# Attention scores in 64-row halves, banks of twelve heads, and one straight pass over six streams

## The chip, the cores and the metric

The kernel runs on one core of a Trainium2 chip. The metric is device time in microseconds (us) from the first to the last instruction of a whole run, inputs and output in the chip's main memory (DRAM below). Engines in the profile: PE multiplies matrices (PEld is its weight load), DVE, ACT and POOL are the vector, scalar and general engines, SP issues DMAs. PSUM is the accumulator memory that PE writes, in banks of 512 columns of 4 bytes.

## The reference

A recommender network over 2048 rows. Each row has 13 dense and 26 looked-up features, F = 39, each an embedding of 64 numbers. They feed a sum, a dense network (2496-1024-512-256-1), and three attention layers whose result feeds a second such network. The change is in the attention layers:

```python
def _interact(x, wq, wv, wr):
    b, f, e = x.shape
    d = e // H                       # H = 8 heads, d = 8
    q = jnp.einsum('bfe,oe->bfo', x, wq).reshape(b, f, H, d)
    v = jnp.einsum('bfe,oe->bfo', x, wv).reshape(b, f, H, d)
    scores = jnp.einsum('bihd,bjhd->bhij', q, q) / d ** 0.5
    attn = jax.nn.softmax(scores, axis=-1)
    out = jnp.einsum('bhij,bjhd->bihd', attn, v).reshape(b, f, e)
    return jax.nn.relu(out + jnp.einsum('bfe,oe->bfo', x, wr))
...
for i in range(ATT_LAYERS):
    att = _interact(att, att_wq[i], att_wv[i], att_wr[i])
```

## The kernel before

Four stages follow one another: `dnn_stage` for the first network (it also gathers the rows into `x_dram`), `attention_stage`, `dnn_stage` for the second network, and `finish_stage`.

In `attention_stage` 24 samples (CHUNK: 8 groups of 3) through one layer make one **unit**. There are 5 streams of chunks. A step is 5 streams times 3 layers, 15 units, and 120 rows; 18 steps make 270 units. They run in `pass_chunks`, a straight piece of 9 steps (135 units) in a hardware loop of two turns. Each engine has its own written-out list; semaphores alone tie them together.

A unit has 8 **slots**, one for each group of 3 samples (3 x 39 = 117 rows). What happens to a slot:

- **Scores**, PE, L903: two matmuls into one PSUM bank of `psS`, one for each half of the heads. Weights are 117 columns of `q_bd`, 128 rows deep. What moves is 156 columns of `q_heads` (4 heads x 39). A matmul in f32 is two instructions in the profile.
- **Maximum**, DVE, L953: over 39 columns, for 8 heads, 312 columns in all.
- **Diagonal**, POOL, L996: writes minus the maximum onto a diagonal, `m_diag`, 312 columns.
- **Shift**, PE, L910: one matmul adds `m_diag` to the bank.
- **Exponential**, ACT, L1009: from the bank to `e_sb`.
- **Mix**, PE, L925: 8 matmuls (16 instructions), 32 weight columns and 39 moving ones, into `psO`. The 32 weight columns are 24 of values and 8 that sum the exponentials.

`psS` is a ring of 4 banks, so the scores of slot n wait for the exponential of slot n - 4. PE takes slots in pairs (PAIR = 2): scores of two slots, shifts of the two before, mixes of the two before those.

Once in a unit there are also, on PE, values (L742, 16 instructions, two 64-row halves in different banks of `psP`) and projection (L733, 4 instructions, again two 64-row halves), and for units of the first layer a transpose of the input (L725). All use `psP`, from which ACT copies: `spread` L763 three times, `act_copy_qr` L755 twice, `act_take` L750. DVE turns the mixed result (L770), inverts the sums (L773), normalizes (L777), turns back (L783), adds the residual (L787) and applies relu in two halves (L793), which gives the `x` of a later unit.

SP carries data through DRAM, in this order for each unit: `write_o` (L713), `read_q` (L704 three times, L708 four times), `read_o` (L719 twice), in five units of 15 also `store_out` (L691) and `load_xt` (L684), then `write_q` (L697 twice). Each can wait, and all behind it wait too.

Ahead of the loop a block (L636 to L675) loads constants and fills buffers, and a second block (L798 to L847) prepares the first units; `clear` resets semaphores between blocks.

Of the kernel before, what the change touches and what calls it, by code (L numbers as in the profile page):

```python
# [38 lines left out]
H = 8  # L39
D = 8  # L40
# [7 lines left out]
STREAMS = 5  # L48
STEP = STREAMS * CHUNK
ROUNDS = 9  # L50
# [506 lines left out]
def attention_stage(nc, sem, a, x_dram, att_dram, ident, clear, F, K0, STEPS):  # L557
# [11 lines left out]
    E_RING, V_RING, X_RING, Q_RING, RING = 6, 3, 3, 3, 4  # L569
# [3 lines left out]
    with ExitStack() as ctx:  # L573
# [16 lines left out]
        m = sb("m", [T, RING, H])  # L590
        m_diag = sb("m_diag", [T, RING, H, F], F32R)
        e_sb = sb("e_sb", [T, E_RING, H, F])
# [12 lines left out]
        zeros_ready = sem("lanes_set")  # L605
# [10 lines left out]
        q_in = sem("q_in")  # L616
# [15 lines left out]
        sems = xt_in + [x_turned, x_ready, out_ready, stored, qr_done, qr_copied, q_out, q_in, v_done, v_spread,  # L632
                        s_done, max_done, diag_ready, shifted, exp_done, mix_done, o_copied, recip_done, normed,
                        turned_back, o_out, o_in, res_added]

        with nc.Block() as block:  # L636
            @block.sync
            def _(sp):
                for dst, name in ((ones_raw, "ones_block"), (sum_columns, "sum_columns"), (is_sample, "is_sample"),
                                  (minus_diag, "minus_diag")):  # L640
                    sp.dma_start(dst[:], a[name]).then_inc(consts_in, 16)
                sp.dma_start(wqr[:].rearrange("p l n -> p (l n)"), a["att_wqr"]).then_inc(consts_in, 16)
                sp.dma_start(wv[:].rearrange("p l n -> p (l n)"), a["att_wv"]).then_inc(consts_in, 16)
                sp.wait_ge(zeros_ready, 1)
                for s in range(Q_RING):
                    sp.dma_start(q_dram[s, :, PACK].rearrange("r hf x -> r (hf x)"),
                                 q_heads[0][0:32, 0].rearrange("p hf x -> p (hf x)")).then_inc(zeros_stored, 16)
                sp.wait_ge(zeros_stored, 16 * Q_RING)

            @block.gpsimd  # L650
            def _(pool):
                for s in range(Q_RING):
                    nc.gpsimd.memset(q_heads[s][:], 0.0).then_inc(zeros_ready, 1)
                for t in (o_back, mixed, x_out, o_dense):
                    nc.gpsimd.memset(t[:], 0.0).then_inc(consts_ready, 1)

            @block.vector
            def _(dve):
                nc.vector.memset(psO[:], 1.0).then_inc(consts_ready, 1)
                nc.vector.memset(psS[:], 0.0).then_inc(consts_ready, 1)  # L660
                nc.vector.memset(m_diag[:].bitcast(F32), 0.0).then_inc(consts_ready, 1)
                for t in (e_sb, o_turned, o_normed):
                    nc.vector.memset(t[:], 1.0).then_inc(consts_ready, 1)
                for s in range(Q_RING):
                    nc.vector.memset(q_bd[s][:], 0.0).then_inc(consts_ready, 1)
                for s in range(STREAMS):
                    nc.vector.memset(qr[s][:], 0.0).then_inc(consts_ready, 1)
                nc.vector.memset(v_sb[:], 0.0).then_inc(v_done, 1)
                dve.wait_ge(consts_in, 96)
                nc.vector.tensor_copy(ones_block[:], ones_raw[:]).then_inc(consts_ready, 1)  # L670
                dve.wait_ge(v_done, 1)
                nc.vector.tensor_copy(
                    v_sb[:].rearrange("p r g h c -> p (r g h) c")[:, :, PACK * D:32],
                    sum_columns[0:T, :].unsqueeze(1).to_broadcast([T, V_RING * GROUPS * H, D])) \
                  .then_inc(consts_ready, 1)  # L675

        clear([consts_in, v_done])
# [22 lines left out]
        def read_q(sp, ring):  # L700

            lanes = q_dram[ring].rearrange("r s hf (g f) -> s r (hf g) f", f=F)
            for k in range(PACK):
                sp.dma_start(q_bd[ring][k:P:LANES, :, :, k, :].rearrange("p hf g f -> p (hf g) f"), lanes[k]) \  # L704
                  .then_inc(q_in, 16)
            heads = q_dram[ring].rearrange("(q d) s hf x -> q (d s) (hf x)", q=QUADS)
            for q in range(QUADS):
                sp.dma_start(q_heads[ring][32 * q:32 * q + 32, q, :, :].rearrange("p hf x -> p (hf x)"), heads[q]) \  # L708
                  .then_inc(q_in, 16)
# [87 lines left out]

        with nc.Block() as block:  # L798
            @block.sync
            def _(sp):  # L800
                for s in range(STREAMS):
                    load_xt(sp, s, s * CHUNK)
                for k in range(2):
                    sp.wait_ge(qr_copied, 2 * (k + 1))
                    write_q(sp, k, k)
                    if k == 0:
                        sp.wait_ge(q_out, Q_OUT)
                        read_q(sp, 0)
# [3 lines left out]
                sp.wait_ge(q_out, 2 * Q_OUT)  # L812
                sp.wait_ge(q_in, Q_IN)
                for s in range(STREAMS):
                    sp.wait_ge(xt_in[s], XT * (2 if s < 2 else 1))

            @block.tensor
            def _(pe):
                for s in range(2):
# [3 lines left out]
                    pe_turn(pe, s)  # L823
                pe.wait_ge(x_ready, 2)
                pe_project(pe, 0, 0)
                pe.wait_ge(qr_copied, 2)
                pe_values(pe, 0, 0)
                pe.wait_ge(v_spread, PACK)
                pe_project(pe, 1, 0)
                pe.wait_ge(xt_in[2], XT)  # L830
                pe.wait_ge(qr_copied, 4)
                pe_turn(pe, 2)

            @block.scalar
            def _(act):
# [3 lines left out]
                act.wait_ge(qr_done, 2)  # L839
                act_copy_qr(act, 0)  # L840
# [3 lines left out]
                act.wait_ge(qr_done, 4)  # L844
                act_copy_qr(act, 1)
# [3 lines left out]
        layer = lambda u: u // STREAMS % LAYERS  # L849
        is_out = lambda u: layer(u) == LAYERS - 1  # L850

        def pass_chunks(row, rounds):

            units = rounds * UNITS
            slots = GROUPS * units

            first = lambda u: layer(u) == 0
            turned = lambda u: sum(first(k + 3) for k in range(u + 1))
            outs = lambda u: sum(is_out(k - 3) for k in range(u + 1))
            loads = lambda s, u: sum(first(k + 2) and stream(k + 2) == s for k in range(u + 1))  # L860

            with nc.Block() as block:
                @block.sync
                def _(sp):
                    for u in range(units):

                        if u:
                            sp.wait_ge(turned_back, u)
                        write_o(sp, u % 3)
                        if u:  # L870
                            sp.wait_ge(q_out, Q_OUT * u)
                        read_q(sp, (u + 1) % Q_RING)
                        sp.wait_ge(o_out, O_OUT * (u + 1))
# [252 lines left out]
```

## Time and profile before

| | |
|---|---|
| median of 3 runs | 5020.49 us (5016.41 to 5033.36) |
| the profiled execution, its own time | 5000.05 us |
| its span, first to last instruction | 4998.2 us |
| mean granted TensorE clock | 0.974 of full |
| PE busy | 4332.6 us (87%) |
| DVE, POOL, ACT busy | 3018.8, 2497.1, 2076.8 us |
| DMA engines, mean over the span | 102 GB/s |
| attention: first to last score matmul | 909.8 to 4247.3 us |

Busy time is the union of an engine's instructions, and a matmul's record is longer than the time for which it holds the array, since matmuls overlap. So the rate of a burst is read from the starts of its neighbours, not from a mean duration. "idle before" is the time for which the engine had nothing to do ahead of an instruction, with what ended it.

### The profile page before, as it was taken

The page shows a single profiled execution, that of the slowest core. Times are in us where ns is not written, and L with a number is a line of the kernel's source. Part 1 is how long each engine was busy: PE and PEld are TensorE (multiplying, and loading weights), DVE is VectorE, ACT ScalarE, POOL GpSimd, SP SyncE. Part 2 cuts the span into 40 slices and gives each one's busy share as a digit, 9 for nine tenths or more (in the row PEclk, how much of TensorE's full clock was granted, in tenths as well). Part 3 has the DMA queues.
Part 4 walks back from the last instruction along what each step waited for, and adds up shares of the span by engine and source line. Part 5 has one row for each costly group of instructions (what it writes and reads, how often), then busy time and mean ns, then how long its engine had stood idle before and what let it go on. Part 6 is the DMA issues. An engine that isn't in the chain of part 4 may idle for free. (4 is left out here: it accounts for less than half of the span.)

```text
span 4998.2 us, 148935 instructions
## 1 busy us (share of the span) xinstructions
PE 4332.6 (87%) x60917; PEld 3575.1 (72%) x60917; DVE 3018.8 (60%) x4903; ACT 2076.8 (42%) x4284; POOL 2497.1 (50%) x2600
## 2 busy tenths in 40 slices
PE   0999998788888889888889888889889889799999
PEld 0898987566666666666667666667667666699898
DVE  1554554577677677677667677667667667333332
ACT  0333332344444444444444444444444444333333
POOL 5777771455555556555556556556556556000000
PEclk9999999899999999999999999999999999899999
DMA  5222211555555555554555555554555555410100
GB/s 177 56 43 54 55 42 20 110 125 124 129 126 123 128 127 123 126 127 121 129 118 122 130 127 124 126 127 119 126 128 121 125 131 121 152 41 20 41 20 1
DMA packets 943705, 510.38 MB, mean 102 GB/s; under 512 B 717138, under 2 KB 891874, under 8 KB 936594
## 3 DMA queue, kind: packets, MB, share of 16 engines
q1 hardware_dynamic: 926066, 474.67, 39.6%
q0 software_dynamic: 13728, 14.08, 2.2%
q10 hardware_dynamic: 3296, 13.12, 0.7%
q8 instruction: 424, 6.95, 0.6%
q14 instruction: 191, 1.56, 0.1%
HBM read 304.40 MB, written 197.21 MB: 100 GB/s over the span
## 5 line engine op out<-in xcount | busy, mean ns | idle before, releaser
L996 POOL TENSOR_TENSOR m_diag<-m,minus_diag 117x312 fp32r<-117x312 f32 x2160 | 1938.9, 908 | 1443.1 <-DVE m L953 1396.4
L903 PE MATMUL psS<-q_heads,q_bd 128*117 128x156 f32 x8640 | 1553.6, 314 | 169.7 <-DMA q_heads<-q_rows 65.9
L1009 ACT ACTIVATE e_sb<-psS 117x312 f32<-117x312 f32 x2160 | 917.0, 433 | 1780.3 <-PE psS L910 1780.3
L953 DVE TENSOR_REDUCE m<-psS 117x8 f32<-117x312 f32 x2160 | 997.8, 472 | 977.5 <-PE psS L903 960.4
L903 PEld LDWEIGHTS psS<-q_heads,q_bd 128*117 128x117 f32 x8640 | 1195.5, 181 | 512.9 <-issue 202.0
L910 PE MATMUL psS<-m_diag,ones_block 117*117 117x312 f32 x2160 | 672.0, 375 | 16.3 <-POOL m_diag L996 14.8
L763 ACT ACTIVATE v_sb<-psP,is_sample 117x512 f32<-117x512 f32 x813 | 558.7, 687 | 2.0 <-PE psP L742 2.0
L925 PEld LDWEIGHTS psO<-e_sb,v_sb 117*32 117x32 f32 x34560 | 401.2, 111 | 210.8 <-issue 158.4
L378 PE MATMUL dnn_ps<-dnn_xT,dnn_w_part 128*128 128x256 f32 (+1 forms) x3840 | 498.7, 291 | 53.7 <-PEq L91 53.7
L225 POOL DMA_INDIRECT dnn_x<-in_table,dnn_rows_now x325 | 450.9, 1387 | 185.3 <-issue 96.6
L925 PE MATMUL psO<-e_sb,v_sb 117*32 117x39 f32 x34560 | 531.1, 204 | 2.8 <-DVE o_turned L770 2.2
L378 PEld LDWEIGHTS dnn_ps<-dnn_xT,dnn_w_part 128*128 128x128 f32 (+1 forms) x3840 | 481.3, 197 | 70.4 <-issue 54.4
L378 PE MATMUL att_ps<-att_xT,att_w_part 128*128 128x256 f32 (+1 forms) x3840 | 495.5, 290 | 23.7 <-PEq L91 23.7
L378 PEld LDWEIGHTS att_ps<-att_xT,att_w_part 128*128 128x128 f32 (+1 forms) x3840 | 477.9, 195 | 40.5 <-issue 24.5
L910 PEld LDWEIGHTS psS<-m_diag,ones_block 117*117 117x117 f32 x2160 | 357.0, 183 | 81.6 <-POOL m_diag L996 81.4
L336 DVE TENSOR_TENSOR att_w_part<-att_w_sb,att_w_part 128x1280 fp32r<-128x1280 f32 x128 | 191.0, 1493 | 363.6 <-ACT att_w_part L333 363.6
L733 PE MATMUL psP<-x,wqr 64*128 64x468 f32 x1088 | 289.7, 603 | 92.7 <-ACT v_sb L763 91.2
L742 PE MATMUL psP<-wv,x 64*117 64x64 f32 x4336 | 286.1, 272 | 45.1 <-ACT x L750 43.8
L333 ACT ACTIVATE dnn_w_part<-dnn_w_sb 128x1280 fp32r<-128x1280 f32 x128 | 163.0, 1274 | 382.1 <-PE dnn_ps L378 382.1
L787 DVE TENSOR_TENSOR mixed<-o_dense,qr 64x936 f32<-64x936 f32 x270 | 307.6, 1139 | 18.4 <-DMA o_dense<-o_rows 10.0
L333 ACT ACTIVATE att_w_part<-att_w_sb 128x1280 fp32r<-128x1280 f32 x128 | 163.0, 1274 | 368.7 <-PE att_ps L378 348.8
L742 PEld LDWEIGHTS psP<-wv,x 64*117 64x117 f32 x4336 | 251.0, 182 | 64.0 <-issue 51.9
(78 smaller groups left out, 3258.3 us busy)
## 6 DMA issues: line engine op xcount, KB each, us to landing
q_heads<-q_rows SPq DMA_DIRECT2D x1084, 78.0 KB
o_rows<-o_back SPq DMA_DIRECT2D x270, 312.0 KB
q_rows<-qr SPq DMA_DIRECT2D x544, 117.0 KB
q_bd<-q_rows SPq DMA_DIRECT2D x813, 78.0 KB
o_dense<-o_rows SPq DMA_DIRECT2D x540, 117.0 KB
xt<-x_rows SPq DMA_DIRECT2D x194, 117.0 KB
att_rows<-x_out SPq DMA_DIRECT2D x180, 117.0 KB
x_rows<-dnn_x SPq DMA_DIRECT2D x16, 1248.0 KB, 4.6
```

What stands on the lines that cost most here:

```text
L225: nc.gpsimd.indirect_dma_start(out=x[:, q, (ND + n) * E:(ND + n + 1) * E], out_offset=None, in_=a["table"], in_offset=bass.IndirectOffsetO ...
L333: nc.scalar.activation(w_part[:, i % 2, HI], raw_piece(i), ACT.Copy).then_inc(w_hi, 1)
L378: last = nc.tensor.matmul(ps[:, t % 4, :], w_part[0:k, i % 2, wp, c - j * KH, :], xT[0:k, xp, c, :], start=(c == 0 and m == 0), stop=(c == ...
L742: last = nc.tensor.matmul(psP[0:T, half, g * E:(g + 1) * E], x[ring][rows, g].rearrange("p s f -> p (s f)"), wv[rows, layer, :], start=Tru ...
L763: nc.scalar.activation(dst, src, ACT.Copy, scale=is_sample[0:T, k:k + 1]).then_inc(v_spread, 1)
L787: nc.vector.tensor_tensor(flat(mixed), o_dense[E:P].rearrange("p s x -> p (s x)"), flat(qr[s]), ALU.add) \
L903: last = nc.tensor.matmul(psS[0:T, k % RING, hf * HC:(hf + 1) * HC], q_bd[u % Q_RING][:, hf, k % GROUPS].rearrange("p s f -> p (s f)"), q_ ...
L910: nc.tensor.matmul(psS[0:T, k % RING, 0:H * F], ones_block[0:T, 0:T], m_diag[:, k % RING].rearrange("p h f -> p (h f)"), start=False, stop ...
L925: last = nc.tensor.matmul(psO[32 * q:32 * q + 32, hf, mg * F:(mg + 1) * F], v_sb[:, mu % V_RING, mg, h, :], e_sb[:, k % E_RING, h, :], sta ...
L953: nc.vector.tensor_reduce(m[:, n % RING, :], psS[0:T, n % RING, 0:H * F].rearrange("p (h f) -> p h f", h=H), AX_X, ALU.max).then_inc(max_d ...
L996: nc.gpsimd.tensor_tensor(m_diag[:, n % RING], m[:, n % RING, :].unsqueeze(2).to_broadcast([T, H, F]), minus_diag[0:T, :].unsqueeze(1).to_ ...
L1009: nc.scalar.activation(e_sb[:, k % E_RING].rearrange("p h f -> p (h f)"), psS[0:T, k % RING, 0:H * F], ACT.Exp, scale=SCALE) \
```

## The change

The number of units is the same, 270: 6 streams, 18 units and 144 rows in a step, 15 steps. What changes:

- **Scores.** Each half of the heads of a group (a *part*: 117 rows, 4 heads, 156 columns) is formed by two matmuls instead of one, over rows 0 to 63 and 64 to 127 of `q_bd`, with the 78 columns of two heads each. The two write into different banks, b and b + 1. Three groups (six parts) fill a pair of banks: 468 columns in each, 12 heads.
- **Banks.** The chain of maximum, diagonal, shift and exponential runs once for each bank: 1440 times with 468 columns, where it ran 2160 times with 312. `psS` still has 4 banks, `e_sb` now 8 places. A unit is 16 parts, so 5 1/3 banks; three units are 8 pairs of banks. All scores of a pair wait for both banks' exponentials.
- **Order.** The work of a unit is placed by bank number (`values_at`, `turn_at`, `project_at`, `add_at`, `mixed_at`), not by slot. On ACT the three `spread` of a unit, and its two copies, now stand side by side.
- **Lead.** SP reads the q of unit u + 2 during unit u (before: u + 1), and the residual is added 4 units behind (before: 3). SP's order is read_o, store_out, load_xt, write_q, write_o, read_q.
- **One pass.** No hardware loop: the 270 units stand in one block.
- **Setup.** One block instead of two, with fewer buffers filled; two units' q are read ahead instead of one.

```diff
-STREAMS = 5
+STREAMS = 6
...
-    E_RING, V_RING, X_RING, Q_RING, RING = 6, 3, 3, 3, 4
+    E_RING, V_RING, X_RING, Q_RING, RING = 8, 3, 3, 3, 4
+    HALF = 3
+    LAG = STREAMS - 2
+    HEADS = HALF * QUADS
+    PARTS = HALVES * GROUPS
...
+        values_at = lambda u: PARTS * u // HALF // 2 * 2
+        turn_at = lambda u: (PARTS * u + 6) // HALF // 2 * 2
+        project_at = lambda u: (PARTS * u + 10) // HALF // 2 * 2
+        add_at = lambda u: -(-PARTS * u // HALF) + 1
+        mixed_at = lambda u: -(-(PARTS * (u + 1) + 2 * HALF) // (2 * HALF)) * 2 + 1
...
-                            for hf in range(HALVES):
-                                last = nc.tensor.matmul(psS[0:T, k % RING, hf * HC:(hf + 1) * HC],
-                                                        q_bd[u % Q_RING][:, hf, k % GROUPS].rearrange("p s f -> p (s f)"), q_heads[u % Q_RING][:, :, hf, cols],
-                                                        start=(hf == 0), stop=False, skip_group_check=True)
-                            last.then_inc(s_done, 1)
...
+                    if b >= RING:
+                        pe.wait_ge(exp_done, b - RING + 2)
+                    for j in range(2 * HALF):
+                        u, g, hf = (HALF * b + j) // PARTS, (HALF * b + j) % PARTS // HALVES, (HALF * b + j) % HALVES
+                        if u >= 2 and (HALF * b + j) % PARTS == 0:
+                            pe.wait_ge(q_in[u % 2], Q_IN * (u // 2))
+                        for r in range(2):
+                            rows = slice(64 * r, 64 * r + 64)
+                            last = nc.tensor.matmul(psS[0:T, (b + r) % RING, j * HC // 2:(j + 1) * HC // 2],
+                                                    q_bd[u % Q_RING][rows, hf, g].rearrange("p s f -> p (s f)"),
+                                                    q_heads[u % Q_RING][rows, 2 * r:2 * r + 2, hf, g * F:(g + 1) * F],
+                                                    start=(j == 0), stop=False, skip_group_check=True)
+                            if j == 2 * HALF - 1:
+                                last.then_inc(s_done, 1)
...
+                for b in range(0, banks, 2):
+                    scores(b)
+                    if b >= 2:
+                        shift(b - 2)
+                    if b >= 2:
+                        shift(b - 1)
...
-        with nc.Fori(0, STEPS // ROUNDS) as turn:
-            pass_chunks(turn * (ROUNDS * STEP), ROUNDS)
```

On PE, in the middle of the stage, the order before is this (from a unit's values on; `q_heads1` holds its q, `x2` the next unit's input, `x0` that of the one after):

```order
L742 MATMUL psP<-wv,x2 117x64 x8
L903 MATMUL psS<-q_heads1,q_bd1 117x156 x4
L910 MATMUL psS<-m_diag,ones_block 117x312 x2
L925 MATMUL psO<-e_sb,v_sb 32x39 x16
L903 MATMUL psS<-q_heads1,q_bd1 117x156 x4
L910 MATMUL psS<-m_diag,ones_block 117x312 x2
L925 MATMUL psO<-e_sb,v_sb 32x39 x16
L733 MATMUL psP<-x0,wqr 128x468 x2
L903 MATMUL psS<-q_heads1,q_bd1 117x156 x4
```

The same place in the changed kernel:

```order
L954 MATMUL psO<-e_sb,v_sb 32x39 x40
L704 MATMUL psP<-wv,x1 117x64 x8
L926 MATMUL psS<-q_heads0,q_bd0 117x78 x12
L935 MATMUL psS<-m_diag,ones_block 117x468 x2
L954 MATMUL psO<-e_sb,v_sb 32x39 x24
L695 MATMUL psP<-x2,wqr 128x468 x2
L926 MATMUL psS<-q_heads0,q_bd0 117x78 x8
L926 MATMUL psS<-q_heads1,q_bd1 117x78 x4
L935 MATMUL psS<-m_diag,ones_block 117x468 x2
L954 MATMUL psO<-e_sb,v_sb 32x39 x24
L704 MATMUL psP<-wv,x2 117x64 x8
```

A round of scores, shifts and mixes now covers three groups, and values and projection stand after one, two or no round between them. The number of mixes in a round varies, because a unit does not end with a pair of banks.

On DVE before, from the addition of the residual on:

```order
L787 TENSOR_TENSOR mixed<-o_dense,qr 64x936
L953 TENSOR_REDUCE m<-psS 117x8 x2
L793 TENSOR_SCALAR x_out<-mixed 64x468 x2
L953 TENSOR_REDUCE m<-psS 117x8 x2
L770 STREAM_TRANSPOSE o_turned<-psO 128x640
L953 TENSOR_REDUCE m<-psS 117x8
L773 RECIPROCAL recips<-o_turned 128x60
L953 TENSOR_REDUCE m<-psS 117x8
L777 TENSOR_TENSOR o_normed<-o_turned,recips 128x20x3x8
```

On DVE in the changed kernel, from the inversion of the sums on:

```order
L735 RECIPROCAL recips<-o_turned 128x60
L739 TENSOR_TENSOR o_normed<-o_turned,recips 128x20x3x8
L983 TENSOR_REDUCE m<-psS 117x12
L745 STREAM_TRANSPOSE o_back<-o_normed 128x640
L749 TENSOR_TENSOR mixed<-o_dense,qr 64x936
L983 TENSOR_REDUCE m<-psS 117x12
L755 TENSOR_SCALAR x<-mixed 64x468 x2
L983 TENSOR_REDUCE m<-psS 117x12
L732 STREAM_TRANSPOSE o_turned<-psO 128x640
```

The same six other operations stand between fewer maxima, so that two of them can follow one another between two maxima.

On SP before, one unit of those that store and load:

```order
L713 DMA o_rows<-o_back 256x1x312 [waits turned_back]
L704 DMA q_bd0<-q_rows 32x16x39 [waits q_out]
L704 DMA q_bd0<-q_rows 32x16x39 x2
L708 DMA q_heads0<-q_rows 32x624 x4
L719 DMA o_dense<-o_rows 32x3x312 [waits res_added,o_out]
```

On SP in the changed kernel:

```order
L659 DMA q_rows<-qr0 32x3x312 [waits qr_copied]
L659 DMA q_rows<-qr0 32x3x312
L675 DMA o_rows<-o_back 256x1x312 [waits o_out,turned_back]
L666 DMA q_bd0<-q_rows 32x16x39 [waits q_out]
L666 DMA q_bd0<-q_rows 32x16x39 x2
L670 DMA q_heads0<-q_rows 32x624 x4
L681 DMA o_dense<-o_rows 32x3x312 [waits o_out,res_added]
```

The wait for `q_out` ahead of `read_q` is now for the write just issued, of the same unit's q, as it already was before; what is new is that the values read are used one unit later.

## Rows read from the trace of the kernel before

**Rows 1.** The page: each engine's busy time, share of the span, instructions.
```profile
PE 4332.6 (87%) x60917; PEld 3575.1 (72%) x60917; DVE 3018.8 (60%) x4903; ACT 2076.8 (42%) x4284; POOL 2497.1 (50%) x2600
```

**Rows 2.** Busy time by stretch; mid-attention; then granted clock, DMA share, GB/s.
```profile
2000.00:3000.00 1000.00, 877.06 (x15202) 678.52 (x15202) 696.30 (x1205) 466.42 (x1074) 575.51 (x643) 0.98 0.55 125
```

**Rows 3.** All score matmuls: durations (ns), first and last start (us).
```profile
L903 PE MATMUL psS<-q_heads,q_bd x8640: 293/297/611, 909.8 to 4247.3; 128*117 128x156 f32 x197
```

**Rows 4.** Who waited for whom: engine, line, releaser; total us, times, longest.
```profile
PEld psS L903 <- ACT e_sb L1009: 179.0, 403, 0.6
```

**Rows 5.** Timeline of PE, one unit: start us, us, instruction group.
```profile
2503.07 1.04 PE L742 MATMUL psP<-wv,x 64*117 64x64 f32 x16
2504.04 1.34 PE L903 MATMUL psS<-q_heads,q_bd 128*117 128x156 f32 x8
2505.10 0.55 PE L910 MATMUL psS<-m_diag,ones_block 117*117 117x312 f32 x2
2505.58 0.49 PE L925 MATMUL psO<-e_sb,v_sb 117*32 117x39 f32 x32
2506.04 1.70 PE L903 MATMUL psS<-q_heads,q_bd 128*117 128x156 f32 x8
...
2509.07 1.06 PE L733 MATMUL psP<-x,wqr 64*128 64x468 f32 x4 [0.37 <-ACT v_sb L763]
2510.06 1.33 PE L903 MATMUL psS<-q_heads,q_bd 128*117 128x156 f32 x8
...
2514.73 1.04 PE L742 MATMUL psP<-wv,x 64*117 64x64 f32 x16
```

**Rows 6.** Timeline of PE, the same values, of a window ending at 2503.41 us.
```profile
2503.07 0.52 PE L742 MATMUL psP<-wv,x 64*117 64x64 f32 x6
```

**Rows 7.** Groups by line and form: count, busy us, mean ns; idle before.
```profile
L996 POOL TENSOR_TENSOR m_diag<-m,minus_diag 117x312 fp32r<-117x312 f32 x2160 | 1938.9, 908 | 1443.1 <-DVE m L953 1396.4 <-PE psS L910 5.3
L953 DVE TENSOR_REDUCE m<-psS 117x8 f32<-117x312 f32 x2160 | 997.8, 472 | 977.5 <-PE psS L903 960.4
L1009 ACT ACTIVATE e_sb<-psS 117x312 f32<-117x312 f32 x2160 | 917.0, 433 | 1780.3 <-PE psS L910 1780.3
L763 ACT ACTIVATE v_sb<-psP,is_sample 117x512 f32<-117x512 f32 x813 | 558.7, 687 | 2.0 <-PE psP L742 2.0
L787 DVE TENSOR_TENSOR mixed<-o_dense,qr 64x936 f32<-64x936 f32 x270 | 307.6, 1139 | 18.4 <-DMA o_dense<-o_rows 10.0
L777 DVE TENSOR_TENSOR o_normed<-o_turned,recips 128x480 f32<-128x480 f32 x270 | 282.8, 1047 | 0.0
L755 ACT ACTIVATE qr<-psP 128x468 f32<-128x468 f32 x544 | 276.1, 566 | 4.1 <-PE psP L733 4.1
L793 DVE TENSOR_SCALAR x<-mixed 64x468 f32<-64x468 f32 x360 | 218.4, 607 | 2.4
```

**Rows 8.** Timeline of POOL: one operation alone, two beside a DVE addition.
```profile
2505.44 0.80 POOL L996 TENSOR_TENSOR m_diag<-m,minus_diag 117x312 fp32r<-117x312 f32 x1 [0.88 <-DVE m L953]
...
2513.84 2.39 POOL L996 TENSOR_TENSOR m_diag<-m,minus_diag 117x312 fp32r<-117x312 f32 x2 [0.39 <-DVE m L953]
```

**Rows 9.** Timeline of SP's queue in a unit that stores and loads.
```profile
2562.02 0.57 SPq L713 DMA_DIRECT2D o_rows<-o_back  x1
2565.36 2.39 SPq L704 DMA_DIRECT2D q_bd<-q_rows  x3
...
2573.67 0.91 SPq L697 DMA_DIRECT2D q_rows<-qr  x2
```

**Rows 10.** Timeline, SP at the stage's start, then PE's first scores of each turn.
```profile
858.64 0.34 SPq L641 DMA_DIRECT2D ones_raw<-in_ones_block  x1
...
886.02 5.25 SPq L684 DMA_DIRECT2D xt<-x_rows  x10
...
909.81 2.40 PE L903 MATMUL psS<-q_heads,q_bd 128*117 128x156 f32 x8 [6.03 <-PEq L91]
...
2584.06 2.43 PE L903 MATMUL psS<-q_heads,q_bd 128*117 128x156 f32 x8 [9.89 <-issue]
```

More of the change, by code:

```diff
@@ L838, in _ @@
                     act_take(act, s)
-                act.wait_ge(qr_done, 2)
-                act_copy_qr(act, 0)
+                for s in range(2):
+                    act.wait_ge(qr_done, 2 * (s + 1))
+                    act_copy_qr(act, s)
+                act.wait_ge(consts_in, CONSTS)
                 act.wait_ge(v_done, 2)
@@ L849, in attention_stage @@
         layer = lambda u: u // STREAMS % LAYERS
+        step = lambda u: u // UNITS
+        first = lambda u: layer(u) == 0
         is_out = lambda u: layer(u) == LAYERS - 1
[L852 to L873, printed above, removed]
-                        sp.wait_ge(res_added, u + 1)
-                        read_o(sp, u % 3)
-                        if is_out(u - 3):
-                            sp.wait_ge(out_ready, outs(u))
-                            store_out(sp, row + ((u - 3) // UNITS) * STEP + stream(u - 3) * CHUNK + BEHIND)
-                        if first(u + 2):
-                            if turned(u - 1):
-                                sp.wait_ge(x_turned, turned(u - 1))
-                            load_xt(sp, stream(u + 2), row + ((u + 2) // UNITS + 1) * STEP + stream(u + 2) * CHUNK)
@@ new lines, in attention_stage, with at @@
+        units = STEPS * UNITS
+        banks = units * PARTS // HALF
+        added = units - LAG
+        values_at = lambda u: PARTS * u // HALF // 2 * 2
[3 more added lines that the diff above has]
+        mixed_at = lambda u: -(-(PARTS * (u + 1) + 2 * HALF) // (2 * HALF)) * 2 + 1
+        def at(b, when):
+            near = HALF * b // PARTS
+            return next((u for u in range(max(near - 3, 0), near + 2) if when(u) == b and u < units), None)
@@ new lines, in mixed_before, with mixes_due @@
+        def mixed_before(b):
+            done = -PARTS
+            for k in range(0, b, 2):
+                edge = (done // PARTS + 1) * PARTS
+                target = HALF * (k - 2)
+                done = edge if done < edge < target else target
+            return done
+        mixes = [mixed_before(b) for b in range(0, PARTS, 2)]
+        def mixes_due(b):
+            return mixes[b % PARTS // 2] + b // PARTS * HALF * PARTS
+        turned = lambda u: sum(first(k) for k in range(2, u + 1))
@@ new lines, in _ @@
+                    if u is not None and u + 1 < units:
+                        act.wait_ge(v_done, 2 * (u + 1))
+                        if u >= V_RING - 1:
+                            act.wait_ge(mix_done, PARTS * (u - V_RING + 2))
+                        for part in range(PACK):
+                            spread(act, (u + 1) % V_RING, part)
+                    u = at(b - 1, turn_at)
+                    if u is not None and u + 2 < units and first(u + 2):
+                        act.wait_ge(x_turned, turned(u + 2))
+                        act_take(act, (u + 2) % X_RING)
```

392 lines of the change are left out of this document (195 added, 197 removed).

## The prediction

> **What bounds the kernel now.** I read the page first, then the busy time of a stretch, then PE's timeline of one unit, and last the groups by line and SP's queue.
>
> PE is the busiest engine, at 87% of the span [rows 1]. The attention stage holds most of the time: its score matmuls reach from 909.8 to 4247.3 us [rows 3], which is 3337.5 us for 270 units, 12.36 us a unit. In mid-stage PE is busy 877 us of 1000 and DVE 696 [rows 2]. So a unit costs PE 10.8 us of busy time and DVE 8.6. The clock there is 0.98 of full, at its upper level nearly always, so it offers nothing.
>
> The reader should next see where a unit's time goes [rows 5]. From values to values it is 11.66 us (2503.07 to 2514.73). An unhindered round of scores, shifts and mixes takes 2.00 us (2504.04 to 2506.04): 1.06 for 8 score matmuls, 0.48 for two shifts, 0.46 for 32 mixes. Values add 0.97, projection 0.99. Four rounds and these two are 9.96 us of work. The other 1.70 us are stalls in the chain scores, maximum, diagonal, shift, exponential, scores of the bank's next use; the longest row of such waits of PE is for the exponential, 403 times, at most 0.6 us each [rows 4]. So PE's work sets the end together with a ring of four banks, and a saving on PE counts nearly whole where the ring keeps up.
>
> Not every unit is like this one. In a unit that stores and loads, SP's queue runs without a pause but for the DMA it waits for: from write_o at 2562.02 to the end of write_q at 2574.58 it is 12.56 us [rows 9], of which 3.3 are write_o and the wait for the q just written (2562.02 to 2565.36). With 180 plain units at 11.66 and the one pause of 9.89 us [rows 10], the 3337.5 us leave 13.6 for each of the 90 others: 12.56 of SP's queue, and about 1 us of waits between it and the engines.
>
> **The change, term by term.** First the score matmuls. Before, 8 take 1.06 us, so 133 ns each with 156 columns [rows 5]; with 78 the columns alone would take 66 ns. Values have the new form already: 64-row halves side by side, 117 weight columns, different banks, 64 moving columns. Their burst of 6 has a length of 0.52 us [rows 6] and that of 16 one of 1.04 [rows 5], so 5 more pairs take 0.52, or 104 ns for a pair of instructions, though each record is much longer. Two halves do run together, and the pair costs 104 ns for 64 columns. I take 104 for 78 columns too, since the projection's halves, with 468 columns, also run at the rate of their columns (four in 0.99 us [rows 5], where one after another at 133/156 ns a column they would be 1.60), so 78 columns stay hidden below the 104. Bounds: 66 ns if 104 were an artefact of short columns, 208 if the halves did not overlap here. Six parts in two banks are 24 instructions, 12 pairs, 1.25 us; before, six parts took 12 x 133 = 1.60. A unit saves 8/3 x 0.35 = 0.93 us.
>
> The Trainium skill ("TensorE: Matmul & The Clock Gate", section LDWEIGHTS) gives a weight load about P/1.2 ns, P being its columns, however few its rows. For 117 columns that is an estimate of 98 ns, and the trace agrees with its 104. The same skill ("TensorEngine Tiling (Array Packing)", Theoretical Speedup) promises up to 2x for 64 rows, which would be 66 ns; the rows speak against it here.
>
> A second thing speaks against the change. Values begun at 2503.07 are followed by scores at 2504.04, 0.97 us for 8 pairs that take 0.83 [rows 5, 6]: 0.14 us lie between 64-row and 128-row work. Scores and shifts were of one kind before; now each round has this gap between them, and the shift's weights are loaded in the open (0.10, the pair's price). The skill's tiling page, Key Properties, says that a change of mode drains the engine, as this gap shows. Against it, the gap between values or projection and scores goes.
>
> So a new round costs 2.00 - 1.06 + 1.25 for scores, + 0.24 for the gap, + 0.15 for 16 more mixes (32 in 0.46 with gaps, some 0.29 without), + 0.13 for half as many more shift columns: 2.71 us for three groups, against 3.00. A unit has 8/3 rounds, 7.23, values 0.83, projection 0.85: **8.91 us of PE work** where it was 9.96.
>
> The other engines. A maximum of 312 columns takes 472 ns, an exponential 433, a copy of 468 columns 566 [rows 7]. ACT's slope is (566 - 433)/156 = 0.85 ns a column, so an exponential of 468 takes 566. For DVE I take 1 ns a column from the same two sorts of row (bounds 0.85 and the plain ratio 1.51): 635 ns. Per unit DVE's maxima go from 8 x 472 = 3.78 to 16/3 x 635 = 3.39 us, so DVE needs about 8.2 us. POOL's diagonal took 0.80 us alone; two beside an addition on DVE took 2.39 [rows 8], so the addition and the normalization (1.14 and 1.05 us [rows 7]) hold POOL up. I take 1.06 for 468 columns, with that delay; the bound above is the mean times 1.5, 1.36.
>
> Now the ring. Alone, its chain over two rounds is: scores 1.35 and 0.2 to be seen, maximum 0.64, a diagonal 1.06 and the second behind it 1.06, shift and its report 0.5, exponential 0.57, small gaps: 5.5 us, or 2.8 a round. That is above the 2.71 of PE's round, but values or projection follow three rounds in four, so the bare chain does not bind; DVE's other work in it does. I walked the eight pairs of banks that make three units, each engine in its order. The scores of the pairs begin at 0, 3.8, 9.3, 12.8, 16.2, 20.5, 24.1 and 27.5 us, the next cycle at 31.0. The longest step (3.8 to 9.3) shows why: normalization, turn, addition and two maxima stand one behind another on DVE, then relu (2 x 0.6 [rows 7]) ends at 8.4, and only then may the projection (0.85) run. The walk gives 31.0/3 = 10.3 us; I take **10.4 for a plain unit**. It was 11.66: 180 x 10.4 = 1872 us.
>
> For the 90 storing units SP's order is the same cycle, only begun elsewhere; its 12.56 us stay. The earlier read of q gives one unit of lead, which can take up the 1 us of waits and some 3 us in each run of six such units; PE's part alone would be 10.8. I take **12.5** (bounds 12.0 and today's 13.6): 90 x 12.5 = 1125 us. The stage's units sum to 2997 us against 3337.5: **-340**.
>
> The setup. From the stage's first DMA (858.64) to the first scores (909.81) it is 51.2 us; from the first load of x (886.02) 23.8 [rows 10]. Now that load is the first DMA, and a second read of q comes on top (4.1 us and its wait), so about 28: **-23**. The end of the loop's first turn, 9.89 us of idle PE [rows 10], goes too; it is inside the 3337.5. Memsets that are left out lay in the first 27 us of the setup. The e_sb ring of 8 costs nothing. The dense stages are untouched.
>
> Sum: -340 - 23 = -363. The profiled execution had 5000.05 us, so it would be 4637; the median of the runs is 20 us above it, which gives **4657**, say 4660.
>
> **The rivals.** (a) POOL and DVE scale with the columns, 1.36 and 0.71 us. The walk's chain then grows by about 0.7 us a round where it binds, and a plain unit takes 11.1: +126, so **4785**. For it: both engines' mean is all that the rows give for sure. Against: POOL was idle 1443 us before its diagonals [rows 7].
>
> (b) SP binds more than said, 13.2 in the storing units, because faster plain units leave its transfers less room (the DMA share is 0.55 already [rows 2]): +63, **4720**.
>
> (c) The stalls shrink more than the walk says, since DVE's records overlap a little; 9.9 us a plain unit: -90, **4570**.
>
> (d) The ring binds and the gain on PE is lost in stalls: plain units stay at 11.65, storing ones 12.9; 2097 + 1161 = 3258, with the setup -103: **4917**.
>
> (e) The slower side: the two halves of a score do not run together, because their pieces of a bank are interleaved with the other's. A pair then takes 208 ns; 12 x 104 = 1.25 us more a round, 720 rounds: +899, **5560**. It decides from the point where a pair takes 363/8640 = 42 ns more than I say, 146 ns. Against it: values and projection, both in two banks, overlap in every unit.
>
> (f) The promised 2x on scores, 66 ns a pair: 0.46 a round less on PE, but DVE's 8.2 and relu's place hold a unit at 9.5: -160, **4500**.
>
> **How the numbers follow.** Forecast 0.55, (a) 0.15, (b) 0.10, (c) 0.08, (d) 0.06, (e) 0.04, (f) 0.02. A measurement of this kernel can tell about 0.3%, 15 us, from no change. All cases but (e) are faster by more than that; a mix of (d) with worse could come near zero, for which I leave 0.02. Faster 0.94, same 0.02, slower 0.04. The range for 8 in 10 takes in (a), (b) and (c), with some room: 4530 to 4810.
>
> **What would show it.** In the profile after: pairs of score matmuls 104 ns apart (24 in 1.25 us), not 66 or 208; a gap of 0.24 us before the first shift; maxima near 635, diagonals near 1060, exponentials near 566 ns; plain units of 10.4 us with PE's longest wait the one of the projection for relu; SP without a pause at 12 to 12.6 us in the storing units; first scores some 28 us after the stage's first DMA, and no idle 10 us in mid-stage. It is wrong if PE waits longest for the diagonal, or if the plain units are SP's too.

## The result and the profile after

| | before | after |
|---|---|---|
| median | 5021.27 us (10 runs) | 5391.22 us (9 runs, 5320.14 to 5438.58) |
| profiled execution, span | 4998.2 us | 5401.2 us |
| mean granted TensorE clock | 0.974 | 0.789 |
| first to last score matmul | 3337.5 us | 3760.4 us |

The changed kernel takes 1.069 times as long (1.065 to 1.073), counted from the five of its nine runs that lie within 1.5% of the fastest; the two medians of the table give 1.074. Forecast were 4660 us, 7% less.

The page shows where to look at once: TensorE's clock in 40 slices, high in the dense networks at both ends and low in attention.

```profile
PEclk8999997778776666676787777677867577699999
```

Busy time of the changed kernel in mid-stage (us, with counts: PE, PEld, DVE, ACT, POOL; then granted clock, DMA share, GB/s), to be held against [rows 2]:

```profile
1500.00:4000.00 2500.00, 2229.49 (x38830) 1750.62 (x38832) 1644.44 (x2189) 1014.14 (x1891) 1040.36 (x946) 0.71 0.49 110
```

PE is as busy as before (89%, before 88% in the same window), at 0.71 of the clock. The timeline of PE has a round at each level; it is the counterpart of [rows 5]:

```profile
2501.30 2.65 PE L926 MATMUL psS<-q_heads,q_bd 64*117 64x78 f32 x24
2503.88 1.13 PE L935 MATMUL psS<-m_diag,ones_block 117*117 117x468 f32 x2
...
2510.58 1.03 PE L704 MATMUL psP<-wv,x 64*117 64x64 f32 x16
2511.45 1.41 PE L926 MATMUL psS<-q_heads,q_bd 64*117 64x78 f32 x24
2512.79 0.93 PE L935 MATMUL psS<-m_diag,ones_block 117*117 117x468 f32 x2
2513.65 0.67 PE L954 MATMUL psO<-e_sb,v_sb 117*32 117x39 f32 x48
2516.32 1.05 PE L695 MATMUL psP<-x,wqr 64*128 64x468 f32 x4 [2.00 <-DVE x L755]
2517.21 0.95 PE L926 MATMUL psS<-q_heads,q_bd 64*117 64x78 f32 x16
2520.24 0.64 PE L926 MATMUL psS<-q_heads,q_bd 64*117 64x78 f32 x8 [2.08 <-DMA q_heads<-q_rows]
```

The granted clock of the two stretches:

```profile
2500.00:2507.00 7.00, 7.00 (x96) 4.92 (x96) 5.37 (x8) 2.02 (x4) 4.91 (x4) 0.50 0.40 98
2509.50:2516.50 7.00, 5.00 (x173) 4.14 (x174) 6.83 (x10) 3.76 (x7) 3.01 (x3) 1.00 0.42 98
```

At the upper level (2.4 GHz) the 24 score matmuls take 1.34 us (2511.45 to 2512.79), as forecast: 1.25 and a first load of 0.10. At the lower one (1.2 GHz) they take 2.58. Two waits that the forecast did not have at this size stand there too, 2.00 us for relu and 2.08 us for q. Right behind them the granted clock falls, and for 31 us, in which PE is busy for all but 0.4 us, it stays at the lower level:

```profile
2522.00:2552.70 30.70, 30.31 (x403) 24.34 (x396) 18.45 (x25) 11.11 (x21) 13.25 (x12) 0.50 0.35 83
```

What the other engines' operations take now, beside [rows 7]:

```profile
L1031 POOL TENSOR_TENSOR m_diag<-m,minus_diag 117x468 fp32r<-117x468 f32 x1440 | 1581.6, 1106 | 2206.7 <-DVE m L983 1919.7 <-PE psS L935 268.3 <-issue 18.7
L983 DVE TENSOR_REDUCE m<-psS 117x12 f32<-117x468 f32 x1440 | 901.9, 637 | 1263.6 <-PE psS L926 1251.8
L739 DVE TENSOR_TENSOR o_normed<-o_turned,recips 128x480 f32<-128x480 f32 x266 | 359.5, 1351 | 9.2
```

And what PE waited for longest (beside [rows 4]; total us, times, longest). Its waits for relu at the projection, forecast as the longest, come to 109.2 us:

```profile
PE psS L926 <- DMA q_heads<-q_rows: 236.8, 138, 4.2
```

### The profile page after: what moved, and what is told of

Same layout as the page of the kernel before. It is cut to its first block and busy times, and to the rows that moved or that the text cites. A ratio compares the mean times of both kernels' runs of the same rounds, so it can differ in the third digit from the quotient of the medians.

```text
span 5401.2 us, 159336 instructions
## 1 busy us (share of the span) xinstructions
PE 4741.9 (88%) x68671; PEld 3932.1 (73%) x68671; DVE 3146.1 (58%) x4148; ACT 2050.4 (38%) x3553; POOL 2135.8 (40%) x1876
## 5 line engine op out<-in xcount | busy, mean ns | idle before, releaser
L1031 POOL TENSOR_TENSOR m_diag<-m,minus_diag 117x468 fp32r<-117x468 f32 x1440 | 1581.6, 1106 | 2206.7 <-DVE m L983 1919.7
L926 PEld LDWEIGHTS psS<-q_heads,q_bd 64*117 64x117 f32 x17280 | 1385.4, 244 | 491.7 <-issue 313.8
L926 PE MATMUL psS<-q_heads,q_bd 64*117 64x78 f32 x17280 | 1448.5, 330 | 260.6 <-DMA q_heads<-q_rows 236.8
L983 DVE TENSOR_REDUCE m<-psS 117x12 f32<-117x468 f32 x1440 | 901.9, 637 | 1263.6 <-PE psS L926 1251.8
L1044 ACT ACTIVATE e_sb<-psS 117x468 f32<-117x468 f32 x1438 | 740.2, 561 | 1212.1 <-PE psS L935 1207.1
L954 PEld LDWEIGHTS psO<-e_sb,v_sb 117*32 117x32 f32 x34432 | 503.8, 135 | 304.9 <-issue 291.5
L935 PE MATMUL psS<-m_diag,ones_block 117*117 117x468 f32 x1438 | 684.0, 547 | 33.2 <-POOL m_diag L1031 29.7
L695 PE MATMUL psP<-x,wqr 64*128 64x468 f32 x1080 | 401.5, 831 | 133.3 <-DVE x L755 109.2
L717 ACT ACTIVATE qr<-psP 128x468 f32<-128x468 f32 x540 | 275.0, 562 | 490.0 <-PE psP L695 490.0
L739 DVE TENSOR_TENSOR o_normed<-o_turned,recips 128x480 f32<-128x480 f32 x266 | 359.5, 1351 | 9.2
L749 DVE TENSOR_TENSOR mixed<-o_dense,qr 64x936 f32<-64x936 f32 x266 | 341.2, 1283 | 8.3
```

Of the source, the lines that this page charges most:

```text
L695: nc.tensor.matmul(psP[:, half, 0:XN], wqr[rows, layer, :], x[ring][rows].rearrange("p g s f -> p (g s f)"), start=True, stop=True) \
L739: nc.vector.tensor_tensor(blocks(o_normed).rearrange("p b (d s) -> p b s d", s=LANES)[:, :, 0:PACK, :], blocks(o_turned)[:, :, 0:PACK * D] ...
L926: last = nc.tensor.matmul(psS[0:T, (b + r) % RING, j * HC // 2:(j + 1) * HC // 2], q_bd[u % Q_RING][rows, hf, g].rearrange("p s f -> p (s ...
L935: nc.tensor.matmul(psS[0:T, b % RING, 0:HALF * HC], ones_block[0:T, 0:T], m_diag[:, b % RING].rearrange("p h f -> p (h f)"), start=False, ...
L954: last = nc.tensor.matmul(psO[32 * q:32 * q + 32, hf, g * F:(g + 1) * F], v_sb[:, u % V_RING, g, hf * QUADS + q, :], e_sb[:, (k // (2 * HA ...
L983: nc.vector.tensor_reduce(m[:, b % RING, :], psS[0:T, b % RING, 0:HALF * HC].rearrange("p (h f) -> p h f", h=HEADS), AX_X, ALU.max).then_i ...
```

## The experiments

Twelve kernels ran, on several chips, each beside the kernel before, so the ratio to it is what to compare. "Clock" is the granted clock of the profiled execution from 1500 to 4000 us; before has 0.99 there. A *filler* is a matmul whose result nobody uses.

| run | scores: rows x columns of a matmul | also changed | ratio (95%) | clock |
|---|---|---|---|---|
| changed kernel | 64 x 78, side by side | | 1.069 (1.065 to 1.073) | 0.71 |
| e1 | 128 x 156 | | 0.972 (0.971 to 0.974) | 0.96 |
| e2 | 64 x 78, side by side | all else as before, but a coarser wait | 1.261 (1.258 to 1.264) | 0.61 |
| e3 | 64 x 78, side by side | one filler a unit | 1.033 (1.031 to 1.036) | 0.87 |
| e4 | 64 x 78, side by side | q read first | 1.053 (1.046 to 1.060) | 0.73 |
| e5 | 64 x 78, side by side | two kinds of filler | 1.063 (1.059 to 1.068) | 0.88 |
| e6 | 128 x 156 | q read first | **0.962** (0.960 to 0.964) | 0.96 |
| e7 | 128 x 78, twice as many | | 1.071 (1.069 to 1.073) | 0.96 |
| e8 | 64 x 78, side by side | e5's fillers, q first | 1.016 (1.014 to 1.018) | 0.93 |
| e9 | 64 x 78, one after another | | 1.237 (1.233 to 1.242) | 0.61 |
| e10 | 128 x 78, half left out | | 1.009 (1.007 to 1.012) | 0.77 |
| e11 | 128 x 156 | q first, relu first | 0.961 (0.959 to 0.964) | 0.95 |
| e12 | 64 x 78, side by side | q first, relu first | 1.028 (1.023 to 1.034) | 0.77 |

### Form or waits

**e1, one part undone.**

```diff
-                        for r in range(2):
-                            rows = slice(64 * r, 64 * r + 64)
-                            last = nc.tensor.matmul(psS[0:T, (b + r) % RING, j * HC // 2:(j + 1) * HC // 2],
...
+                        last = nc.tensor.matmul(psS[0:T, (b + j // HALF) % RING, j % HALF * HC:(j % HALF + 1) * HC],
+                                                q_bd[u % Q_RING][:, hf, g].rearrange("p s f -> p (s f)"),
+                                                q_heads[u % Q_RING][:, :, hf, g * F:(g + 1) * F],
```

> The changed kernel with one part undone: each part's scores are again one matmul over all 128 rows with 156 columns; banks of 468 columns, order, lead, single pass and setup stay as changed. Theory F (form): the half-row scores, each pair of which takes 104 ns for 78 columns, are what brings the granted clock down. Then the clock returns to 0.95 or more, six parts' scores take 1.6 us, and the time is 4850 to 5020 us. Theory W (waits): the clock falls because PE now stands for 2 us at a time for relu and for q. Those waits stay here, so the clock stays near 0.79, the scores cost more still, and the time is 5400 us or more.

Measured: 0.972, 4844.75 us, clock 0.96. The form theory holds; e1 is faster than both kernels. Its PE waits no less than the changed kernel's: 292.2 us for q (changed kernel 236.8) and 99.9 for relu (109.2). One thing besides the form differs: e1 reports the first bank of a pair as soon as its own three parts are done, so its maximum can begin earlier. e7 below does not, and keeps the clock too. The mid-stage row, and PE's wait for q:

```profile
1500.00:4000.00 2500.00, 2143.03 (x39081) 1719.13 (x39077) 1942.25 (x2584) 1203.06 (x2236) 1229.65 (x1117) 0.96 0.55 129
```
```profile
PE psS L924 <- DMA q_heads<-q_rows: 292.2, 192, 4.3
```

**e2, one part alone.**

```diff
-                            for hf in range(HALVES):
-                                last = nc.tensor.matmul(psS[0:T, k % RING, hf * HC:(hf + 1) * HC],
...
+                        if n >= 2:
+                            pe.wait_ge(exp_done, n)
+                        for j in range(4):
+                            gg, hf = (n + j // 2) % GROUPS, j % 2
+                            for r in range(2):
+                                rows = slice(64 * r, 64 * r + 64)
```

> The kernel before with one part of the change alone: the scores of a pair of slots are formed by 64-row halves with 78 columns, each half in its own bank of 312 columns; both wait for both banks' exponentials. All else is as before. Theory F: the clock falls to about 0.8 and the time is 5150 to 5450 us. Theory W: no new long wait, so the clock stays at 0.95 or more and the time is 4900 to 5020 us (PE work less by 0.5 us a unit).

Measured: 1.261, 6283.53 us, clock 0.61. The side is right, the size far off: in the old structure the halves, together with the coarser wait that they need there, cost far more than in the new one. That wait is 1.27 us of idle PE in the round at 2511.75; over the run PE stood for exponentials for 369 us at these scores, where it was 53:

```profile
2509.39 0.66 PE L913 MATMUL psS<-m_diag,ones_block 117*117 117x312 f32 x2
2509.99 0.49 PE L928 MATMUL psO<-e_sb,v_sb 117*32 117x39 f32 x32
2511.75 1.05 PE L904 MATMUL psS<-q_heads,q_bd 64*117 64x78 f32 x16 [1.27 <-ACT e_sb L1013]
```

So e2 is not the form alone, and how its loss divides between form and wait was not measured. That the new banks and order are not what made the change slow is shown by e1, which keeps them.

**e3, more work on purpose.**

```diff
+                        for _ in range(1):
+                            nc.tensor.matmul(psP[:, 1, 0:468], ident[:], q_heads[u % Q_RING][:].rearrange("p q hf x -> p (q hf x)")[:, 0:468],
+                                             start=True, stop=True)
                         pe.wait_ge(x_ready, u + 1)
```

> The changed kernel with one useless matmul added in each unit (128 rows, 468 columns, into a part of PSUM that the projection overwrites), just ahead of the projection's wait for relu; it is extra work that the reference does not ask for, 0.8 us at the upper clock. Theory W: it fills the idle time, the clock rises to 0.88 or more and the time falls below 5250 us though work was added. Theory F: the clock moves by less than 0.03 and the time stays within 1% of 5391 us or is longer.

Measured: 1.033, clock 0.87. With 270 useless matmuls the kernel is 3.4% faster. The clock criterion just misses 0.88 within the stage (0.895 over the span), the time meets the waits theory. Neither theory alone explains e1 and e3. A reading that fits both, and that the next runs test, is that the clock goes with how much PE moves through its array, and both waits and half-filled matmuls make that less.

**e4, shorter waits.** `read_q` stands ahead of `write_o` and its wait on SP:

```diff
+                    if u + 2 < units:
+                        sp.wait_ge(q_out, Q_OUT * (u + 1))
+                        read_q(sp, (u + 2) % Q_RING, u % 2)
                     if 0 <= u - 1 < added:
                         sp.wait_ge(turned_back, u)
...
-                    if u + 2 < units:
-                        sp.wait_ge(q_out, Q_OUT * (u + 1))
-                        read_q(sp, (u + 2) % Q_RING, u % 2)
```

> The changed kernel with SP's order mended: read_q is issued right behind write_q, and write_o, with its wait for the turned-back result, after it. Both theories: PE's 237 us of waits for q nearly go. Theory W: the clock rises with it, to 0.85 or more, and the time is 5150 us or less. Theory F: the clock stays at 0.79 and the time falls by at most the 237 us, to 5180 to 5300 us.

Measured: 1.053, clock 0.73, with 5264.56 us in the forecast of the form theory. PE's waits for q went from 236.8 to 119.4 us, not nearly to nothing, and those for relu from 109.2 to 138.8.

### Rows, columns, or both

**e7 and e9.** In e7 `rows = slice(0, P)`: all 128 rows, 78 columns, nothing side by side.

> The changed kernel with 128 rows in each score matmul but still 78 columns of two heads, in the same banks (the other rows of the moving operand are zero, so nothing changes in the result). Nothing runs side by side then: 24 instructions of 104 ns make 2.5 us a round, where the halves took 1.25. Theory C (columns): what counts is how long columns move, here 66 of each 104 ns as in the halves, so the clock falls to 0.8 or less and the time is 5700 us or more. Theory R (rows): what counts is that a matmul fills 64 rows only; then the clock stays at 0.95 or more, and the time is 5150 to 5350 us from the longer scores alone.

In e9 the loop over `r` goes outside that over `j`, so that the halves follow one another:

```diff
-                    for j in range(2 * HALF):
...
-                        for r in range(2):
+                    for r in range(2):
+                        for j in range(2 * HALF):
```

> The changed kernel's half-row matmuls in another order: the six of rows 0 to 63 first, then the six of rows 64 to 127, so that the halves no longer run side by side. 24 instructions then take about 2.5 us a round, as in e7, but with 64 rows each. Theory R (filling 64 rows lowers the clock): the clock is 0.8 or less, time 5700 us or more. Theory M (what counts is for how much of the time columns move, however many rows): as e7, clock 0.94 or more, time 5300 to 5400 us.

e9 came out as theory R had it (1.237, 6257.06 us, clock 0.61), and so did e7 (1.071, 5340.03 us, 0.96). The two kernels have the same number of score matmuls, with the same columns. At the upper clock a burst of 24 takes 2.23 us in e9 and 2.48 in e7, from its start to the shift's:

```profile
2502.41 2.29 PE L926 MATMUL psS<-q_heads,q_bd 64*117 64x78 f32 x24
2504.64 0.68 PE L935 MATMUL psS<-m_diag,ones_block 117*117 117x468 f32 x2
```
```profile
2503.77 2.68 PE L926 MATMUL psS<-q_heads,q_bd 128*117 128x78 f32 x24
2506.25 0.67 PE L935 MATMUL psS<-m_diag,ones_block 117*117 117x468 f32 x2
```

But mid-stage e9 is at 0.61 and e7 at 0.96 (first row e9, the fence below e7):

```profile
1500.00:4000.00 2500.00, 2430.53 (x30608) 2037.10 (x30609) 1303.70 (x1726) 803.90 (x1493) 825.18 (x747) 0.61 0.39 87
```
```profile
1500.00:4000.00 2500.00, 2298.13 (x39882) 1933.98 (x39884) 1690.62 (x2247) 1046.39 (x1943) 1067.73 (x971) 0.96 0.48 113
```

So rows count. The mean of 97% busy does not yet say that the clock falls on a busy PE, since PE's work takes longer at the lower level and so fills the time. The fall at 2635.7 in e9 does, with the rows ahead of it and behind it:

```profile
2612.00:2635.50 23.50, 22.70 (x434) 19.51 (x431) 18.29 (x25) 10.78 (x20) 12.06 (x11) 1.00 0.43 101
2636.00:2697.00 61.00, 61.00 (x666) 50.85 (x657) 28.85 (x38) 17.23 (x33) 18.80 (x18) 0.50 0.31 74
```

In 23.5 us at the upper level PE was idle for 0.80 us, never more than 0.29 at once; then came 61 us at the lower level in which PE was never idle. Four of e9's 28 falls between 1500 and 4000 us have no idle time above 0.3 us in the 5 us before them. The Trainium skill ("TensorE: Matmul & The Clock Gate", Part 1) ties the clock to how busy PE is and names idle gaps as what brings it down; e9 shows that a busy PE can lose it too, and can stay without it.

**e10.** Full rows and half the columns; the scores of half of the heads are left out from the fifth bank on.

```diff
+                        heads = QUADS if b < RING else QUADS // 2
...
+                                                q_heads[u % Q_RING][:, 0:heads, hf, g * F:(g + 1) * F],
```

> As e1 (full-row scores in the changed kernel), but each score matmul moves only 78 of its 156 columns from the fifth bank on: half of the scores are left out, so the result is not the reference's. PE's scores then take 12 x 104 ns = 1.25 us a round, as long as the halves, with the same waits around them, and columns move for as much of the time; but each fills 128 rows. Theory M: the clock falls as it did for the halves, to 0.85 or less, and the time is 5100 us or more. Theory R: the clock stays at 0.94 or more and the time is 4700 to 4850 us.

Measured: 1.009 (5088.62 us, just short of the 5100 named), clock 0.77, with 128 rows in every score matmul. So columns count too. PE's timeline has a long wait for q, with rounds of 1.25 us before it and 2.35 after:

```profile
2504.38 1.45 PE L925 MATMUL psS<-q_heads,q_bd 128*117 128x78 f32 x12
2505.63 0.66 PE L934 MATMUL psS<-m_diag,ones_block 117*117 117x468 f32 x2
...
2511.34 2.62 PE L925 MATMUL psS<-q_heads,q_bd 128*117 128x78 f32 x12 [3.79 <-DMA q_heads<-q_rows]
2513.69 1.11 PE L934 MATMUL psS<-m_diag,ones_block 117*117 117x468 f32 x2
```

Put together, for these runs: the kernels whose scores move as much through the array (rows times columns) as before keep 0.95 or more (e1, e6, e7, e11); those with half of it fall (changed, e2, e4, e9, e10, e12: 0.61 to 0.77), however the half came about, and fillers bring part of it back (e3, e5, e8: 0.87 to 0.93).

The granted clock has only the two levels, so its falls can be counted, and what PE did just before them can be read in the timeline. From 1500 to 4000 us:

| run | PE waits of 1 us or more at the upper level | falls of the clock | mean stay at the lower level after a fall, us |
|---|---|---|---|
| before | 21 | 12 | 6.0 |
| changed kernel | 94 | 64 | 22.3 |
| e1 | 139 | 36 | 4.9 |
| e3 | 126 | 43 | 14.7 |
| e5 | 47 | 40 | 14.6 |
| e7 | 73 | 16 | 13.7 |
| e9 | 22 | 28 | 69.6 |
| e10 | 101 | 73 | 15.7 |

In the changed kernel, e1, e3, e5, e7 and e10 every fall has a wait of 1 us or more in the 5 us before it; in e9 21 of 28 do. So "form or waits" was not an either-or. e1 has more of these waits than the changed kernel, but far fewer of them are followed by a fall, and the clock is back after 4.9 us where the changed kernel's stays low for 22.3, with PE 97% busy meanwhile. From 73 such waits e7 has 16 falls and stays low for 13.7 us; e9, with 64 rows, has 28 falls from 22 waits and stays low for 69.6. The waits begin most falls; the form of the scores goes with how many waits do so and with how long the clock stays low.

### What else holds the time

**e5 and e8, a second filler,** 156 columns ahead of each round's scores:

```diff
+                        nc.tensor.matmul(psS[:, b % RING, 0:156], ident[:], wqr[:].rearrange("p l n -> p (l n)")[:, 0:156],
+                                         start=True, stop=False, skip_group_check=True)
```

> The changed kernel with useless matmuls in two places: one a unit ahead of the projection's wait (128 rows, 468 columns, as in the run e3), and one in each round ahead of the scores (128 rows, 156 columns, into the bank that the scores then overwrite; 0.3 us a round or 0.8 us a unit of PE work at the upper clock). The theory is now that the clock falls because too little moves through the array: half-row scores move 78 columns in 104 ns, and PE waits besides. It expects the clock at 0.95 or more and a time of 5000 to 5120 us, below e3's 5150 although PE has 0.8 us more work in each of 270 units. The rival, that half-row work itself lowers the clock whatever else is done, expects 0.9 or less and 5200 us or more.

> Half-row scores, both useless matmuls of e5, and SP's order of e4. With the clock held up and the q waits gone this is the nearest to what was forecast for the change (4660 us), less 0.8 us a unit for the useless matmul of the round: 4750 to 4900 us expected by the theory of the clock; 4950 or more if the stalls between engines were misjudged too.

Neither came out as the theory of the clock had it; each met the other figures that were named for it. e5 takes 5283.88 us, more than e3 (1.063 against 1.033), with the clock all but the same (0.88, 0.87): the second filler gained no clock and cost time. Its rival, that half-row work lowers the clock whatever else is done, is not refuted by e5; e10 shows only that full rows with half the columns lose it too. Why the second filler gained nothing was not found. e8 has the clock at 0.93 and still takes 5064.63 us, beyond the 4950 named for misjudged stalls. So a half-row version with the whole stage at the upper clock was not reached, and whether one could beat e6 stays open.

**e6, e11, e12.**

> Full-row scores as in e1, and SP's order of e4 (read_q ahead of write_o). e1's PE waited 292 us for q at the upper clock. If these waits set the end they go nearly whole: 4600 to 4700 us. If DVE's relu, SP itself or the transfers are next, 4750 to 4830 us.

> As e6 (full rows, q read first), and on DVE the addition and relu stand ahead of inversion, normalization and turn wherever these share a bank's turn. e6's PE waits 104 us in 120 times for relu at the projection. If relu's place in DVE's order sets the plain unit: 4700 to 4770 us. If another step of DVE's chain is just behind: within 0.5% of e6's 4791 us.

> The changed kernel with SP's order of e4 and DVE's order of e11, half-row scores kept. If shorter waits alone could hold the clock up: 0.88 or more, 5050 us or less. If the half-row scores keep it down: clock 0.76 to 0.82 and 5150 to 5280 us.

e6 takes 4791.37 us, 0.962 (its own kernel before 4979.47), the fastest version with e11; the gain over e1 is only 1.1%, and PE still waits 243.9 us for q. Relu first changes nothing (0.961; 4850.6 us on a chip where before takes 5041.09): PE's 120 waits for relu go from 104 to 90 us, while those for q come to 272.5. What e11 moved was not what held relu. In e12 the two mends give 1.028 and clock 0.77: shorter waits help, but the clock stays low.

## Why the prediction was wrong

**The failed step** is in its first part: "The clock there is 0.98 of full, at its upper level nearly always, so it offers nothing." It offers nothing to gain; it was there to be lost. Every duration of PE in the sum was one at 2.4 GHz, and no rival had the clock in it. Rounds at the lower level take 2.58 us for scores that were summed at 1.25. e1 puts a number on the form alone: 1.069 against 0.972, one tenth of the time.

**Score matmuls.** Right at the upper clock: two halves run side by side, 24 in 1.34 us, where 24 full-row matmuls of the same columns, which do not overlap, take 2.48 (e7). The rival (e), halves that don't overlap, didn't happen. The change was slower by another mechanism, and it came with the very saving: each score matmul fills half the rows (e7 and e9) and half the columns (e10) that it did.

**The gap between scores and shift** cannot be told from the first load in the timeline. Over the 246 whole rounds at the upper level the first shift starts 1.39 us after the first score (median), and the first mix 0.86 later: 2.24 us together, where 2.10 were summed (1.25, 0.24 and 0.61). The shifts take 0.59 in e7 and 0.62 in e1. So the sum was near, 0.14 us a round short.

**Maximum, diagonal, exponential** were 637, 1106 and 561 ns, forecast 635, 1060 and 566. DVE's other work was mis-sized: it was left at its old prices, but the normalization rose from 1047 to 1351 ns, the addition from 1139 to 1283 and each half of relu from 607 to 753, together 0.74 us a unit.

**The ring and the walk.** The walk had PE wait for relu at the projection, and it does (2.00 us at 2516.32). It forecast 10.4 us for a plain unit. From values to values, units without a transpose of the input take 11.22 us on average where they lie wholly at the upper level (29 of them) and 17.31 wholly at the lower (19); before it was 11.75 (121 at the upper level). So even at the upper clock less than half of the gain that the walk gave a plain unit came.

**SP** was misread. The earlier read of q was taken as lead. But `read_q` now stands behind `write_o`, which waits for DVE's turned-back result of the unit before. SP's timeline shows write_q ending at 2509.19, then nothing until 2512.93:

```profile
2508.41 0.78 SPq L659 DMA_DIRECT2D q_rows<-qr  x2
2512.93 0.55 SPq L675 DMA_DIRECT2D o_rows<-o_back  x1
2513.53 2.00 SPq L666 DMA_DIRECT2D q_bd<-q_rows  x3
2515.57 2.01 SPq L670 DMA_DIRECT2D q_heads<-q_rows  x4
```

Mending this is worth 1.5% in the changed kernel (e4; 1.053 against 1.069, the intervals leave 0.5 to 2.5%) and 1.1% in e1 (e6). In storing units, from one write_o to the next, the forecast 12.5 us held at the upper level (11.8 on average in the 9 wholly there, 13.5 in 79 before); wholly at the lower level it is 15.1 (12 of them).

**Setup and single pass** came as forecast. The first load is issued at 861.09 and the first scores start at 892.32 us: 31.2 us, where 28 were forecast and it was 51.2.

```profile
861.09 1.90 SPq L646 DMA_DIRECT2D xt<-x_rows  x4
```
```profile
892.32 2.65 PE L926 MATMUL psS<-q_heads,q_bd 64*117 64x78 f32 x24 [16.36 <-PEq L91]
```

**The forecast's size.** The clock is not quite all of it: the plain units at the upper level were 0.8 us longer than forecast (11.22 against 10.4). How long the stage would be with half-row scores and the clock held is open. e6, with q read first and the clock held, takes 3156 us from first to last scores, where the sum had 2997. But e6's scores are the long ones, 0.93 us a unit or 251 us by the forecast's own figures, so it cannot say that the sum was too low.

## What to carry to other kernels

Before packing matmuls tighter on a busy PE, ask what keeps its clock up: a saving that leaves each matmul with fewer rows or columns of the array may lose more in clock than it gains in matmuls, as it did here. Look at the granted clock first, and not at its mean alone: how often it falls, what PE did just before, and how long it stays down. Test with a useless full-width matmul placed where PE waits: if the kernel gets faster though work was added, the clock has a part in it. When a read is moved ahead, check what else stands before it in its queue, and what that waits for.

## What was not expected of the hardware

With 64-row score matmuls one after another the granted clock was 0.61, with falls on a PE that had hardly been idle and 61 us at the lower level without an idle instant (e9); the same number with 128 rows, where what moves in the added rows is zeros, had 0.96 (e7). A useless matmul of 468 columns a unit raised the clock from 0.71 to 0.87 and saved 3.4% of the time (e3).
